# First FFN on eight cores: gate and up of three chunk pairs by seven block products instead of eight

**Profiler page.** The page is one execution under the profiler, slowest core; times in us unless marked ns, Lnnn a source line. Parts: engine busy times, 40 slices in busy tenths (PEclk is TensorE's granted clock), DMA queues, the critical chain, the costliest instruction groups (busy, mean ns, idle before and its releaser), DMA issues.

```text
span 294.4 us, 4097 instructions; the slowest of 8 cores (293.8 to 294.4 us)
## 1 busy us (share of the span) xinstructions
PE 289.8 (98%) x1542; PEld 249.1 (85%) x1542; DVE 132.6 (45%) x286; ACT 161.4 (55%) x315; POOL 157.6 (54%) x88
## 2 busy tenths in 40 slices
PE   8899999999999999999999999999999999999996
PEld 8898888888888888879889898898989898878885
DVE  3874211111111113683453636374535548357673
ACT  2467242333535443245885777747865858686741
POOL 3536625266876852246395097725956183479400
PEclk9999999999999999999999999999999999999999
DMA  6955514243353643003154338470766346147911
GB/s 156 325 198 206 176 47 142 71 124 109 129 196 110 194 142 142 2 0 79 67 160 134 136 93 264 145 213 12 256 165 169 119 140 219 71 143 233 292 48 36
DMA packets 12115, 41.68 MB, mean 142 GB/s; under 512 B 1344, under 2 KB 1600, under 8 KB 12096
## 3 DMA queue, kind: packets, MB, share of 16 engines
q1 hardware_dynamic: 12096, 41.43, 44.6%
HBM read 41.16 MB, written 0.26 MB: 141 GB/s over the span
## 4 chain that ended last, share of the span: by engine, by line
PE 95%; DMA 2%; DVE 1%; ACT 0%; SPq 0%; issue 0%
PE bank L916 24%; PE bank L914 24%; PE bank L915 24%; PE bank L1083 3%; PE bank L1118 3%; PE bank L1123 2%; PE bank L1119 2%; DMA raw<-w_gu_dram 2%; PE bank L971 2%; PE bank L1098 1%; PE bank L1106 1%; PE bank L1042 1%; PE bank L1100 1%; PE bank L922 1%; PE bank L937 1%; PE bank L981 1%
## 5 line engine op out<-in xcount | busy, mean ns | idle before, releaser
L402 POOL TENSOR_TENSOR gu_lo<-raw,gu_hi 128x1024 fp32r<-128x1024 f32 x18 | 46.1, 2570 | 44.3 <-ACT gu_hi L480 44.3
L402 POOL TENSOR_TENSOR wq_lo<-raw,wq_hi 128x1024 fp32r<-128x1024 f32 x16 | 38.7, 2437 | 36.3 <-ACT wq_hi L480 29.6
L914 PE MATMUL bank<-n_hi,gu_hi 128*128 128x512 f32 (+1 forms) x104 | 39.6, 381 | 0.0
L915 PE MATMUL bank<-n_lo,gu_hi 128*128 128x512 f32 (+1 forms) x104 | 39.6, 381 | 0.0
L916 PE MATMUL bank<-n_hi,gu_lo 128*128 128x512 f32 (+1 forms) x104 | 39.6, 381 | 0.0
L704 DVE TENSOR_TENSOR hf<-bank,silu 128x512 f32<-128x512 f32 x14 | 9.7, 691 | 65.6 <-ACT silu L500 65.6
L500 ACT ACTIVATE silu<-bank 128x512 f32<-128x512 f32 x14 | 8.4, 597 | 47.7 <-PE bank L916 46.9
L914 PE MATMUL bank<-d_hi,h_hi 128*128 128x512 f32 (+1 forms) x72 | 28.2, 392 | 0.0
L916 PE MATMUL bank<-d_hi,h_lo 128*128 128x512 f32 (+1 forms) x72 | 27.7, 384 | 0.0
L915 PE MATMUL bank<-d_lo,h_hi 128*128 128x512 f32 (+1 forms) x72 | 27.6, 384 | 0.0
L480 ACT CAST gu_hi<-raw 128x1024 fp32r<-128x1024 f32 x22 | 22.8, 1052 | 4.1 <-DMA raw<-w_gu_dram 4.1
(11 more groups left out here) (179 smaller groups left out, 738.2 us busy)
## 6 DMA issues: line engine op xcount, KB each, us to landing
raw<-w_gu_dram SPq DMA_DIRECT2D x23, 512.0 KB, 4.4
raw<-w_q_dram SPq DMA_DIRECT2D x16, 512.0 KB, 4.3
raw<-w_o_dram SPq DMA_DIRECT2D x16, 512.0 KB, 4.5
raw<-w_d_dram SPq DMA_DIRECT2D x12, 512.0 KB, 5.7
raw<-w_k_dram SPq DMA_DIRECT2D x4, 512.0 KB, 4.3
raw<-w_v_dram SPq DMA_DIRECT2D x4, 512.0 KB, 3.6
x_others<-x_dram SPq DMA_DIRECT2D x3, 256.0 KB, 6.8
raw<-w_gu_dram SPq DMA_DIRECT2D x2, 256.0 KB, 6.5
```

Source lines behind the costliest of these rows:

```text
L402: pool.tensor_tensor(lo, raw[w % RING][:, :], f(hi), ALU.subtract).then_inc(low_pool_done, 1)
L914: pe.matmul(dst, w_hi, m_hi, start=first, stop=False)
L915: pe.matmul(dst, w_hi, m_lo, start=False, stop=False)
```

**Old kernel.**

| | before |
|---|---|
| time, median of 3 runs (lowest to highest) | 297.16 us (296.55 to 298.0) |
| span of the profiled execution, slowest of 8 cores | 294.4 us (293.8 to 294.4) |
| TensorE (PE) busy, share of the span, instructions | 289.8 us, 98%, 1542 |
| weight loads (PEld) | 249.1 us, 85%, 1542 |
| VectorE (DVE) | 132.6 us, 45%, 286 |
| ScalarE (ACT) | 161.4 us, 55%, 315 |
| GpSimd (POOL) | 157.6 us, 54%, 88 |
| DMA moved, mean rate | 41.68 MB, 142 GB/s |
| granted TensorE clock, mean of each core | 0.999 to 1.000 |
| chain that ended last | PE 95%, DMA 2%, DVE 1% |

**Computes.**

```python
def ffn(x, ln_w, gate_w, up_w, down_w):            # gate_w, up_w [1792, 512], down_w [512, 1792]
    nx = x * rsqrt(mean(x * x) + 1e-5) * ln_w
    return (silu(nx @ gate_w.T) * (nx @ up_w.T)) @ down_w.T

# x [2, 512, 512] f32
x = x + 0.5 * ffn(layernorm(x), ...)               # the first FFN: the change acts here
x = x + attention(layernorm(x), w_qkv, w_o)        # 32 query heads, 8 key/value heads of 128, causal, ALiBi on sqrt(distance)
x = x + 0.5 * ffn(layernorm(x), ...)               # FFN2, same weights
```

**Modification.** The two 512-column products of a chunk pair, gate and up, are each seen as a 2 by 2 block product: the two chunks of output columns, two halves of the inner 512 (k 0 and 1, k 2 and 3), and two halves of the tokens (EARLY, LATE). For pairs 3, 4 and 5 the eight block products of each are replaced by Strassen's seven (Winograd's form) of 6 matmuls with 256 columns each: 84 matmuls with 256 columns in place of 48 with 512. They need sums and differences of weight blocks (`s12`, `s4`, and one in place in the raw panel) and of token blocks (`t_full`), split into high and low again, and of the results: ScalarE copies and VectorE adds between the products. The products of a pair run in the order of `MIX`, gate and up alternating, and the down products of the pair before stand behind them. Chunks 2 to 5 have the down product of chunk c-2 behind them. In FFN2 the pairs kept in SBUF are 6 and 1 in place of 5 and 6; for pair 1 the gate and up weights are kept and the down panel is loaded again, in round 0 of the attention.

```diff
+WINO = [3, 4, 5]
+WINO_CHUNKS = [2 * p + e for p in WINO for e in range(2)]
+PLAIN = [c for c in range(NC) if c not in WINO_CHUNKS]
+MIX = [("g", 1), ("u", 1), ("g", 7), ("u", 7), ("g", 6), ("u", 6), ("g", 2), ("u", 2), ("g", 5), ("u", 5),
+       ("g", 4), ("u", 4), ("g", 3), ("u", 3)]
+
+
 FFN1_START = [("gu", 0), ("gu", 1), ("gu", 2), ("d", 0)]
-FFN1_STEP = [([("gu", c + 3)] if c + 3 < NC else []) + ([("d", (c + 1) // 2)] if c % 2 and c < NC - 1 else [])
-             for c in range(NC)]
-for step, panel in zip(range(6, 13), [("k", 0), ("q", 0, 0), ("q", 0, 1), ("v", 0), ("o", 0, 0), ("o", 0, 1)]):
-    FFN1_STEP[step].append(panel)
+FFN1_STEP = {0: [("gu", 3)], 1: [("gu", 4), ("d", 1)], 2: [("gu", 5)], 3: [("gu", 6), ("d", 2)], 5: [("gu", 7)],
+             6: [("gu", 8), ("gu", 9), ("d", 3)], 8: [("gu", 10), ("gu", 11), ("d", 4)],
+             10: [("d", 5), ("gu", 12), ("gu", 13), ("k", 0), ("d", 6), ("q", 0, 0), ("q", 0, 1)],
+             12: [("v", 0), ("o", 0, 0)], 13: [("o", 0, 1)]}
...
+def mixed(pair, kind, i):
+
+    return len(MIX) * WINO.index(pair) + MIX.index((kind, i)) + 1
+
+
+def made_before(pair, each):
+
+    return each * WINO.index(pair)
...
+    if i == 0:
+        values = [("d2", 1)]
...
-PAIRS2 = [NPAIR - 2, NPAIR - 1] + list(range(NPAIR - 2))
-HELD2 = [(NPAIR - 2) % 2, (NPAIR - 1) % 2]
+PAIRS2 = [NPAIR - 1, 1, 0] + list(range(2, NPAIR - 1))
+HELD2 = [(NPAIR - 1) % 2, 1]
...
-LOW_ON_DVE = ({("gu", 1), ("d", 0)} | {("o", g, 1) for g in range(1, NG - 2)} |
+LOW_ON_DVE = ({("gu", 1), ("d", 0)} | {("gu", 2 * p + 1) for p in WINO} | {("d", 3), ("d", 4), ("d", 6), ("q", 0, 1)} | {("o", g, 1) for g in range(1, NG - 2)} |
...
+        def mix_x(m):
+            return mix_bank[m][0][:, 0:2 * P]
+
+        def mix_z(m):
+            return mix_bank[m][0][:, 2 * P:]
+
+        def mix_y(m):
+            return mix_bank[m][1][:, 0:2 * P]
...
+                    if STREAM[w - RING][0] == "gu" and STREAM[w - RING][1] in WINO_CHUNKS[0::2]:
+                        sp.wait_ge(sums_done, made_before(STREAM[w - RING][1] // 2, 4) + 4)
...
+            def whole(n, out):
+                tokens = slice(2 * P * n, 2 * P * (n + 1))
+                pool.wait_ge(n_hi_done, rows_to(2 * n + 1))
+                pool.wait_ge(n_lo_done, rows_to(2 * n + 1))
+                pool.tensor_tensor(out[:, :, :], f(n_hi[:, :, tokens]), f(n_lo[:, :, tokens]), ALU.add).then_inc(n_full, 1)
+
+            def s12_low(pair):
+                b = WINO.index(pair) % 2
+                pool.wait_ge(sums_high_done, made_before(pair, 2) + 1)
+                pool.tensor_tensor(s12_lo[b][:, :, :, :, :], s12[:, :, :, :, :], f(s12_hi[b][:, :, :, :, :]),
+                                   ALU.subtract).then_inc(s12_low_done, 1)
+
+            low(("gu", 2))
+            for c in range(NC):
+                for panel in FFN1_STEP.get(c, []):
+                    if panel == ("gu", 2 * WINO[1]):
+                        pool.wait_ge(t_low_done, 2)
                     low(panel)
+                if c < 2:
+                    whole(c, (n_early, n_late)[c])
+                elif c == 5:
+                    s12_low(WINO[0])
+                elif c // 2 + 1 in WINO[1:] and c % 2 == 0:
+                    s12_low(c // 2 + 1)
...
+                if kind == "gu" and n in WINO_CHUNKS:
+                    if WINO.index(n // 2) >= 2:
+                        act.wait_ge(mixed_done, made_before(n // 2 - 1, len(MIX)))
+                    if n % 2:
+                        act.wait_ge(sums_done, made_before(n // 2, 4) + 3)
...
+            def sums_high(pair, which):
+                b = WINO.index(pair) % 2
+                if WINO.index(pair) >= 2:
+                    act.wait_ge(mixed_done, made_before(pair - 1, len(MIX)))
+                act.wait_ge(sums_done, made_before(pair, 4) + (2, 4)[which])
+                if which == 0:
+                    act.copy(s12_hi[b][:, :, :, :, :], s12[:, :, :, :, :]).then_inc(sums_high_done, 1)
+                else:
+                    act.copy(s4_hi[b][:, :, :, :], s4[:, :, :, :]).then_inc(sums_high_done, 1)
+
+            def tokens_high():
+                for n in range(2):
+                    act.wait_ge(tokens_mixed, 2 * n + 2)
+                    act.copy(t_hi[:, 2 * n:2 * n + 2, :, :], t_full[:, 2 * n:2 * n + 2, :, :]).then_inc(t_high_done, 1)
+
+            def mix_unit(pair, panels):
+                following = pair + 1 if pair + 1 in WINO else None
+
+                act.wait_ge(mixed_done, mixed(pair, "g", 1))
+                act.copy(mix_y("g"), mix_x("g")).then_inc(mix_copied, 1)
+                act.wait_ge(mixed_done, mixed(pair, "u", 1))
+                act.wait_ge(h_done, 2 * pair)
+                act.copy(mix_y("u"), mix_x("u")).then_inc(mix_copied, 1)
+                act.wait_ge(mixed_done, mixed(pair, "g", 7))
+                act.copy(silu_pair[:, 1, LATE], mix_z("g")).then_inc(mix_copied, 1)
+                act.wait_ge(mixed_done, mixed(pair, "u", 7))
+                act.copy(up_late[:, LATE], mix_z("u")).then_inc(mix_copied, 1)
+                act.wait_ge(mixed_done, mixed(pair, "g", 6))
+                act.copy(silu_pair[:, 1, EARLY], mix_y("g")).then_inc(mix_copied, 1)
+                act.wait_ge(mixed_done, mixed(pair, "u", 6))
+                act.copy(up_late[:, EARLY], mix_y("u")).then_inc(mix_copied, 1)
+                high(panels[0])
+                high(panels[1])
+                if following:
+                    sums_high(following, 0)
+                    if panels[2][0] == "gu":
+                        high(panels[2])
+                    sums_high(following, 1)
+                else:
+                    high(panels[2])
+                act.wait_ge(mixed_done, mixed(pair, "g", 4))
+                act.activation(silu_pair[:, 0, EARLY], mix_x("g"), ACT.Silu).then_inc(mix_silu_done, 1)
+                act.wait_ge(mixed_done, mixed(pair, "g", 3))
+                act.activation(silu_pair[:, 0, LATE], mix_y("g"), ACT.Silu).then_inc(mix_silu_done, 1)
+                act.wait_ge(mix_added, made_before(pair, 4) + 3)
+                act.activation(silu_pair[:, 1, :], silu_pair[:, 1, :], ACT.Silu).then_inc(mix_silu_done, 1)
+                for c in (2 * pair, 2 * pair + 1):
+                    act.wait_ge(h_done, c + 1)
+                    act.copy(h_hi[c % HELD][:, :], hf[c % 2][:, :]).then_inc(h_hi_done, 1)
+                for panel in panels[2 if following and panels[2][0] != "gu" else 3:]:
+                    high(panel)
...
-                for panel in FFN1_STEP[c]:
-                    high(panel)
+                if c in WINO_CHUNKS[0::2]:
+                    mix_unit(c // 2, FFN1_STEP[c])
+                elif c in PLAIN:
+                    ffn_step(c)
+                    if c == 3:
+                        tokens_high()
+                    elif c == 4:
+                        sums_high(WINO[0], 0)
+                    for panel in FFN1_STEP.get(c, []):
+                        high(panel)
+                    if c == 5:
+                        sums_high(WINO[0], 1)
...
+            def sums(pair):
+                first, second = (raw[NUMBER["gu", 2 * pair + e] % RING][:, :].rearrange("p (m k n) -> p m k n", m=2, k=KT)
+                                 for e in range(2))
+                done = made_before(pair, 4)
+                dve.wait_ge(raw_in[NUMBER["gu", 2 * pair] % RING], 16 * (NUMBER["gu", 2 * pair] // RING + 1))
+                dve.wait_ge(raw_in[NUMBER["gu", 2 * pair + 1] % RING], 16 * (NUMBER["gu", 2 * pair + 1] // RING + 1))
+                if WINO.index(pair):
+                    dve.wait_ge(s12_low_done, WINO.index(pair))
+                dve.tensor_tensor(s12[:, 0, :, :, :], second[:, :, 0:2, :], second[:, :, 2:, :],
+                                  ALU.add).then_inc(sums_done, 1)
+                dve.wait_ge(sums_done, done + 1)
+                dve.tensor_tensor(s12[:, 1, :, :, :], s12[:, 0, :, :, :], first[:, :, 0:2, :],
+                                  ALU.subtract).then_inc(sums_done, 1)
+                dve.tensor_tensor(second[:, :, 0:2, :], first[:, :, 0:2, :], second[:, :, 0:2, :],
+                                  ALU.subtract).then_inc(sums_done, 1)
+                dve.wait_ge(sums_done, done + 2)
+                dve.tensor_tensor(s4[:, :, :, :], first[:, :, 2:, :], s12[:, 1, :, :, :],
+                                  ALU.subtract).then_inc(sums_done, 1)
+
+            def s4_low(pair):
+                b = WINO.index(pair) % 2
+                dve.wait_ge(sums_high_done, made_before(pair, 2) + 2)
+                dve.tensor_tensor(s4_lo[b][:, :, :, :], s4[:, :, :, :], f(s4_hi[b][:, :, :, :]),
+                                  ALU.subtract).then_inc(s4_low_done, 1)
+
+            def mix_tokens():
+                b11, b21 = n_early[:, 0:2, :], n_early[:, 2:, :]
+                b12, b22 = n_late[:, 0:2, :], n_late[:, 2:, :]
+                t1, t2, t3, t4 = (t_full[:, n, :, :] for n in range(4))
```

(216 more changed lines are left out.)

5 lines of the change are left out of this document (3 added, 2 removed).

**Estimate beforehand.** TensorE was taken to bound the kernel where the change acts: 297.16 us less 2.2 us for three pairs' products, plus some 0.4 us of returning waits, gives 295.4 us, with a range of 294.4 to 297.4 us.

**After the run.** Run time went up by 0.53%.

The changed kernel takes 298.46 us (median of 11 runs) against 296.66 us for the kernel before in the same comparison (median of 11): a ratio of 1.0053, 95% interval 1.0041 to 1.0065. It is slower by 1.8 us between the medians (1.6 us by the ratio) where 1.8 us less was forecast. The ratios leave out executions in which a whole die ran at a lowered clock, here one of the 11 of the changed kernel.

A forecast was written before the change was run, and what follows sets the result against it.

The forecast's parts named there:

- TensorE bounds the kernel: From 22 to 112 us TensorE is busy without recorded wait, at full clock; matmul time saved comes off the end.
- the gain of the products: Gate and up of a mixed pair go from 10.8 to 10.1 us: 0.7 us a pair, 2.2 us for three.
- the forecast sum before anything was given back: The 2.2 us gained over three pairs, before some 0.4 us of returning waits is set against it.
- The copies between products: ScalarE's copy of 256 columns after the first gate product just fits before the third, 1.44 us in.
- the later pairs: Down blocks of 5.4 us hide sums, casts and adds; VectorE about 9 us in each 15 us, ScalarE as much.
- The wait at the first mixed pair: Second panel, cast after chunk 5 and then subtracted, comes about when the third product wants it: 0 to 0.7 us once.
- The stretched subtraction: VectorE's subtraction of a panel took up to 2.58 us where 1.22 is usual; its sums and adds might stretch likewise.
- The way to the slower side: Stretched VectorE work makes each mixed pair's third, fifth and last products wait 1 to 1.5 us; about 298.8 us.
- The clock: TensorE was taken at full clock from 22 to 112 us; the sum has no term for a lowered clock.
- The down panel that is loaded again: Adds a cast and a 2.4 us subtraction in a round where GpSimd has idle time; counted as nothing.

**Why the prediction was wrong.**

**The main cause.** TensorE stood still once, for 2.7 us, before the third product of the first mixed pair, and in the profiled execution its clock was at half level for 3.3 us afterwards on seven of the eight cores, 1.5 us more on each of those. These 4.2 us are more than the 2.3 us that the seven products gain over the three pairs; the rest, 1.9 us, is close to the 1.8 us that lie between the measured times (298.46 and 296.66 us). TensorE waited for the low part of a weight panel, which VectorE subtracts; VectorE was late because sums ahead of it took 2.8 to 2.9 us in place of 0.68 us beside GpSimd's subtractions. The loss is shown from both sides: with 12 down matmuls, which stood behind the pair, put into the place of the wait, the kernel took 294.65 us against 296.82 us for the kernel before; and with a wait of 3.1 us put into the kernel before, it took 301.39 us.

**TensorE bounds the kernel, and the gain of the products: right.** A matmul with 256 columns was put at 0.12 us and the gain of a pair at 0.7 us. The second and third mixed pairs took 10.12 us each, 84 x 0.12, where 48 matmuls at 0.227 us took 10.9: 0.8 us a pair. With the wait out of the way (the 12 down matmuls moved into it) the kernel came out 2.2 us faster than before, which was the forecast sum before anything was given back.

**The copies between products, and the later pairs: right.** It was said that ScalarE's copy of the first product just fits before the third, and that later pairs hide their sums and casts behind their down products. No wait of TensorE is recorded in the second and third pair. The copies took 0.36 us; in the second pair the copy began at 76.47 and ended at 76.83, and the third product began at 76.98, so it fitted by 0.15 us. VectorE was put at 9 us of work in 15 us and had 10.4 us in 15.6 us of the second pair's block, 7.1 us in the third's.

**The wait at the first mixed pair: this step failed.** The prediction saw it, put it at 0 to 0.7 us, and it was 2.7 us. It counted the cast of the second panel (1.04 us) and its subtraction (1.21 us) from the moment when chunk 5 would be through ScalarE if all engines were on time. They were not. VectorE had the low parts of the mixed tokens and four sums ahead of the product of chunk 4, two of the sums were stretched by 4.3 us together, and it began that product 5.8 us after its silu; ScalarE waited 6.5 us for it and so took the silu of chunk 5 at 55.60 us where about 53.2 was possible. With GpSimd held back until the four sums were done, these took 0.68 us each, the silu of chunk 5 was taken as soon as TensorE had its input, TensorE's wait fell from 2.5 to 1.2 us (as the trace records it), and the time to 295.81 us. Of the 1.2 us that stayed, about 1 us goes with one more stretched operation (2.14 us in place of 0.69 us); so the 0 to 0.7 us may be right for engines without collisions, but no run took all of them away. Nor did a run change the order of VectorE's own work.

**The stretched subtraction: seen, but priced on the wrong pairs.** The way to the slower side was that VectorE's operations stretch, that each mixed pair then waits 1 to 1.5 us, and that the time ends at about 298.8 us. That the measured 298.46 us lies near it is luck: there was one wait and not three, and a third of its cost was the clock. The stretching is there: sums of 0.68 us took 2.89 and 2.77 us when they began beside a subtraction of GpSimd, and ended 0.54 us after it. It struck the run-up to the first pair, where there is no block of down products to hide it; the later pairs show it too (operations of 0.68 us at 1.6 us) and lose nothing. The Trainium skill, in "SBUF — State Buffer", section "Who interferes with whom", says that a VectorE instruction with two SBUF inputs contends with a GpSimd instruction that reads SBUF, that one with at most one SBUF input does not, and that the order of issue decides which of the two is blocked. The traces agree: both stretched sums have two SBUF inputs and began second, while the product of chunk 5, with one input in PSUM, began at 56.22 us inside a GpSimd subtraction (55.77 to 58.16 us) and took its 0.69 us.

**The clock: left out of the sum.** The prediction priced waits at their length. After the wait the granted clock was 0.50 for 3.3 us, and 15 matmuls took 3.35 us in place of 1.8. With the wait filled by 22 matmuls of no use the clock stayed at 1.00 on all cores and the kernel took 297.50 us, 1.0019 times the kernel before where the changed kernel takes 1.0053: about 1.0 us less. With a wait of 1.2 us, which left the clock at 1.00, the kernel took 295.81 us, 1.2 us more than with none; so what was missing in the sum is the clock behind the long wait. In the profiled execution one core of eight kept its clock through the same wait, and ended at 294.7 us where the seven others ended at 295.5 to 296.8; the metric is the slowest core, so one core that falls is enough.

**The other parts.** The down panel that is loaded again, and the change of the kept pairs, were counted as nothing. They were not tried alone; but the kernel with the wait filled by down products gains 2.2 us (1.8 to 2.7 us by its interval) with them in it, where three pairs of 0.78 us give 2.3 us; so what they cost is small.

**What to carry to other kernels.**

Where a change makes one engine's work shorter and gives the others more to prepare, look at the first use of what they prepare, before the steady state: count the queue of every engine in its own order up to that operand, with collisions of VectorE and GpSimd in it, not each engine's share of busy time. Put work that TensorE has to do anyway (here the down products of an earlier chunk) into the place where the operand is latest: it hides the lateness and keeps the clock. Do not price a wait in a dense row of matmuls at its length alone: in this kernel waits of 2.7 and 3.1 us cost 4.2 and 4.6 us, and one of 1.2 us cost 1.2 us.

**What the runs showed of the hardware that was not expected.**

- A wait of 2.7 us after a dense row was followed by a granted clock of 0.50 for 3.3 us on seven cores of eight in the profiled execution of the changed kernel. Over ten executions of it 25 of 80 cores kept the clock, none in one of them and four in others. After a wait of 3.1 us in the kernel before, 5 of 32 cores kept it. Which cores escape, and why, is not settled by these runs.
- A wait of 1.2 us after a dense row (36 us without a recorded wait) lowered the clock on none of eight cores. In the same run one core, near its start, where TensorE had been busy for 2.9 of the 4 us before, showed 0.50 for about 3 us after a wait of 1.6 us. So the length of the wait is not all that decides.
- A VectorE operation with both inputs in SBUF that starts beside a GpSimd subtraction is not slowed in proportion: it ends 0.54 or 0.55 us after GpSimd's recorded end, so 0.68 us of work became 2.8 to 2.9 us.
